# Cross attention weighed under a provisional maximum, and the last FFN tile transformed by halves

### Which function is being tuned?

```python
scores = jnp.einsum('bqd,bkd->bqk', q, k) * scale      # 256 queries, 4096 context keys + 256 new keys
attn = jax.nn.softmax(scores, axis=-1)
out = jnp.einsum('bqk,bkd->bqd', attn, v)

def act_quant(x):
    scale = 128 / jnp.clip(jnp.max(jnp.abs(x), axis=-1, keepdims=True), 1e-5)
    return jnp.clip(jnp.round(x * scale), -128, 127) / scale
intermediate = jax.nn.silu(gate) * up                  # 512 tokens x 2048
out = act_quant(fwht(intermediate)) @ ternary(w_down).T   # fwht: Walsh-Hadamard over the 2048
```

### Which lines change?

In cross attention, chunks 0 to 6 and the new keys are exponentiated under the maximum of their own scores. Chunk 0 is exponentiated and transposed between the two score tiles of chunk 7, and chunk 7 is weighed last, under the full maximum and into other PSUM banks. The sums of all others are scaled by `fade`, the exponential of the difference of the two maxima, and VectorE adds the last chunk's sums (`add_last`).

In the FFN, the last tile's butterfly steps run on VectorE alone: one step over the full width, and three steps for each half, so that transposes and transforms go by halves. ScalarE clips the tile before it (in negated form, undone when it is copied out), the last tile's maximum is taken in three pieces, and its rounding and its copy out are shared by ScalarE and VectorE. A scalar step of the scale is folded into another in all tiles.

```diff
-            api = nc.vector if hi < P else nc.gpsimd
+            api = nc.gpsimd if lo else nc.vector
...
+        def unit(p):
+            return p if p < LAST else (CPB, LAST)[p - LAST]
+
+        def place(u):
+            return (u + 1) % PU
...
-            for t in range(T4):
+            for t in range(T4 - 1):
                 pool.wait_ge(x_done, 4 * t + 4)
...
+            def weigh(b, p, blocks=None):
+                u = unit(p)
+                n = KT if u < CPB else 2
+                pe.wait_ge(pT_lo, parts(b, p))
+                if p == 0 and b:
                     pe.wait_ge(a_norm, QT)
-                for t in range(KT if u < CPB else 2):
+                sums = PL if u == LAST else PV
+                for t in blocks or range(n):
                     if u < CPB and t % 2 == 0:
                         pe.wait_ge(val_lo, 2 * (CPB * b + u) + t // 2 + 1)
...
+                            last = nc.tensor.matmul(sums[:, q, :], pT[p % 2][m][:, t, q * P:(q + 1) * P], vals,
+                                                    start=(p in (0, PU - 1) and t == 0 and j == 0),
+                                                    stop=(p >= PU - 2 and t == n - 1 and j == 2))
+                if t == n - 1:
                     last.then_inc(pv_done, 1)
...
                     pe.wait_ge(key_lo, CPB * b + j + 1)
-                    score(2 + CPB * b + j, b, kv[j % 2], CH)
-                    if b and j == CPB - 1:
+                    if b and j == 1:
+                        pe.wait_ge(a_norm, QT)
+                    if j < LAST:
+                        score(2 + CPB * b + j, b, kv[j % 2], CH)
+                    else:
+                        score(2 + CPB * b + j, b, kv[j % 2], CH, (0,))
+                        transpose_probs(b, 0)
+                        score(2 + CPB * b + j, b, kv[j % 2], CH, (1,))
+                    if b and j == LAST:
                         totals(2)
-                transpose_probs(b, 0, (0,))
-                transpose_probs(b, 0, (1,))
-                weigh(b, 0, (0,))
+                weigh(b, 0, range(0, 2))
                 transpose_probs(b, 1)
-                weigh(b, 0, (1,))
-                for u in range(1, PU):
-                    if u + 1 < PU:
-                        transpose_probs(b, u + 1)
-                    weigh(b, u)
-                    if b == 0 and u == 3:
+                weigh(b, 0, range(2, KT))
+                for p in range(1, PU):
+                    if p + 1 < PU:
+                        transpose_probs(b, p + 1)
+                    if b == 0 and p == 4:
+                        weigh(b, p, range(0, 2))
                         totals(1)
-                    if b and u == 5:
+                        weigh(b, p, range(2, KT))
+                    else:
+                        weigh(b, p)
+                    if b and p == 5:
...
+            transpose_sums(T4 - 1, (0, 1))
+            transform(T4 - 1, (0, 1))
+            transpose_sums(T4 - 1, (2, 3))
+            for h in range(2):
+                transpose_z(T4 - 2, h)
+            transform(T4 - 1, (2, 3))
+            down_product(T4 - 2)
...
+            def exponent(b, p):
+                u, final = unit(p), int(p == PU - 1)
+                if p == 0 or final:
+                    act.wait_ge(bias_ready, 2 * b + final + 1)
+                if final:
+                    for q in range(QT):
+                        nc.scalar.activation(fade[:, b, q:q + 1], rmax[:, b, 0, q:q + 1], ACT.Exp, bias=mbias[:, b, 1, q:q + 1],
+                                             scale=XSCALE).then_inc(faded, 1)
+                for q in range(QT):
                     s = sraw[:, u, q, :] if u < CPB else oraw[:, b, q, :]
-                    last = nc.scalar.activation(s, s, ACT.Exp, bias=mbias[:, b, q:q + 1], scale=XSCALE,
-                                                accum_out=rsum[:, b, q, u:u + 1])
+                    last = nc.scalar.activation(s, s, ACT.Exp, bias=mbias[:, b, final, q:q + 1], scale=XSCALE,
+                                                accum_out=rsum[:, b, q, place(u):place(u) + 1])
                 last.then_inc(probs_ready, 1)
...
+            def scale_first(b):
+                act.wait_ge(lrec, 2 * b + 2)
+                act.wait_ge(pv_done, PU * b + PU - 1)
                 for q in range(QT):
-                    nc.scalar.activation(acc[:, QT * b + q, :], PV[:, q, :], ACT.Copy, scale=lres[:, b, q:q + 1]).then_inc(a_norm, 1)
+                    nc.scalar.activation(acc[:, QT * b + q, :], PV[:, q, :], ACT.Copy, scale=fres[:, b, q:q + 1]).then_inc(a_scaled, 1)
...
                     if 1 <= j < CPB - 1:
                         keys_high(b, j + 1)
-                    if j == CPB - 1:
-                        values_high(b, 0)
+                    if j == LAST:
+                        exponent(b, 0)
+                        values_high(b, 0, (0,))
...
                         magnitudes(g - 11, g - 11)
-                exponent(b, 0, (0,))
-                probs_high(b, 0, (0,))
-                exponent(b, 0, (1,))
-                probs_high(b, 0, (1,))
+                probs_high(b, 0)
+                values_high(b, 0, (1,))
                 exponent(b, 1)
-                values_high(b, 1, (0,))
+                values_high(b, 1)
                 for u in range(PU):
                     g = 16 * b + 8 + u
                     if 1 <= u < CPB - 1:
                         values_high(b, u + 1)
+                    if u == PU - 1:
+                        scale_first(b)
                     if u >= CPB - 1 and b + 1 < B:
                         keys_high(b + 1, u - CPB + 1)
                     if u + 1 < PU:
                         probs_high(b, u + 1)
-                    if u == 0:
...
-                    act.wait_ge(pv_done, PU + 8)
+                    act.wait_ge(pv_done, PU + PU)
                     nc.scalar.copy(w0[0], KSRC[1]).then_inc(awv_hi, 1)
-                normalise(b)
             act.wait_ge(awk_loaded, 16)
             nc.scalar.copy(knT[0], awk_raw[:, :, :]).then_inc(awk_hi, 1)
             acc_high(1)
...
+            def clip(t, h):
+                act.wait_ge(z_rnd, 2 * t + h + 1)
+                act.wait_ge(zT_full, 2 * t)
+                cols = slice(h * FF // 2, (h + 1) * FF // 2)
+                nc.scalar.activation(zq[:, cols], zr[:, cols], ACT.Relu, scale=-1.0, bias=clipc[:, 0:1]).then_inc(z_ready, 1)
...
+            transform_in(T4 - 1, (0, 1))
             for h in range(2):
-                scale_round(T4 - 1, h)
+                scale_round(T4 - 2, h)
             for h in range(2):
-                z_out(T4 - 1, h)
+                clip(T4 - 2, h)
+            transform_in(T4 - 1, (2, 3))
+            for h in range(2):
+                z_out(T4 - 2, h)
+            scale_round(T4 - 1, 0)
+            z_out(T4 - 1, 0)
...
+            def maximum(b, final):
+                if final:
+                    dve.wait_ge(raw_ready, 2 * (2 + CPB * (b + 1)))
+                    nc.vector.tensor_tensor(rmax[:, b, 1, :], rmax[:, b, 0, :], cmax[:, b, :, PU - 1], ALU.max).then_inc(max_ready, 1)
+                else:
+                    dve.wait_ge(raw_ready, 2 * (1 + CPB * (b + 1)))
+                    nc.vector.tensor_reduce(rmax[:, b, 0, :], cmax[:, b, :, 0:PU - 1], AX.X, ALU.max).then_inc(max_ready, 1)
+                dve.wait_ge(max_ready, 2 * b + final + 1)
+                nc.vector.tensor_scalar(mbias[:, b, final, :], rmax[:, b, final, :], -XSCALE, None, ALU.mult).then_inc(bias_ready, 1)
...
 
             def row_sums(b):
-                dve.wait_ge(probs_ready, PN * (b + 1))
-                nc.vector.tensor_reduce(lsum[:, b, :], rsum[:, b, :, :], AX.X, ALU.add).then_inc(lsummed, 1)
-                dve.wait_ge(lsummed, b + 1)
+                dve.wait_ge(probs_ready, PU * (b + 1))
+                nc.vector.tensor_reduce(lsum[:, b, :], rsum[:, b, :, 0:PU - 1], AX.X, ALU.add).then_inc(lsummed, 1)
+                dve.wait_ge(lsummed, 3 * b + 1)
+                dve.wait_ge(faded, QT * (b + 1))
+                nc.vector.tensor_tensor(lsum[:, b, :], lsum[:, b, :], fade[:, b, :], ALU.mult).then_inc(lsummed, 1)
+                dve.wait_ge(lsummed, 3 * b + 2)
+                nc.vector.tensor_tensor(lsum[:, b, :], lsum[:, b, :], rsum[:, b, :, PU - 1], ALU.add).then_inc(lsummed, 1)
+                dve.wait_ge(lsummed, 3 * b + 3)
                 nc.vector.reciprocal(lres[:, b, :], lsum[:, b, :]).then_inc(lrec, 1)
+                dve.wait_ge(lrec, 2 * b + 1)
+                nc.vector.tensor_tensor(fres[:, b, :], lres[:, b, :], fade[:, b, :], ALU.mult).then_inc(lrec, 1)
+
+            def add_last(b):
+                dve.wait_ge(lrec, 2 * b + 2)
+                dve.wait_ge(pv_done, PU * (b + 1))
+                for q in range(QT):
+                    dve.wait_ge(a_scaled, QT * b + q + 1)
```

(123 more changed lines are left out.)

177 lines of the change are left out of this document (90 added, 87 removed).

### What does the profiler show before the change?

One profiled execution on the slowest core, in us unless ns is written; L12 is line 12 of the kernel. 1 busy time (PEld: TensorE's weight loads), 2 busy tenths in 40 slices (PEclk: granted clock), 3 DMA queues, 4 the chain that ended last, 5 costly groups with the idle time before them and its releaser, 6 DMA issues.

```text
span 445.8 us, 5830 instructions
## 1 busy us (share of the span) xinstructions
PE 411.4 (92%) x2288; PEld 324.7 (73%) x2288; DVE 332.8 (75%) x460; ACT 223.6 (50%) x335; POOL 91.1 (20%) x78
## 2 busy tenths in 40 slices
PE   6999999989989999989999999998989856899696
PEld 5888988867778888877888887887767523574573
DVE  6324599968988779767998586125897999999952
ACT  3457333357746535759767443234553533445172
POOL 3640000000000000000800515400012154762900
PEclk9999999999999999999999999999998996999989
DMA  8954047756552777827474400000000000000001
GB/s 281 404 233 166 8 182 284 282 200 258 203 190 105 278 254 297 293 95 273 157 279 160 170 1 0 1 0 0 2 2 1 0 1 1 1 25 1 24 2 47
DMA packets 9243, 57.52 MB, mean 129 GB/s; under 512 B 1024, under 2 KB 1280, under 8 KB 2688
## 3 DMA queue, kind: packets, MB, share of 16 engines
q1 hardware_dynamic: 8064, 48.76, 29.6%
q10 hardware_dynamic: 1152, 8.39, 4.8%
HBM read 56.10 MB, written 1.05 MB: 128 GB/s over the span
## 4 chain that ended last, share of the span: by engine, by line
PE 70%; DVE 21%; ACT 3%; issue 3%; DMA 1%; POOL 0%; DVEq 0%; ACTq 0%
PE ps L574 21%; PE ps L597 16%; PE ps L332 14%; DVE wst L436 3%; PE ps L584 3%; PE ps L819 2%; DVE wst L435 2%; PE ps L779 2%; DVE wst L1325 2%; DVE asum L1205 2%; PE ps L733 2%; PE ps L620 2%; DVE arena L1163 2%; PE ps L800 2%; DVE wst L1379 1%
## 5 line engine op out<-in xcount | busy, mean ns | idle before, releaser
L887 ACT CAST arena<-stage 128x1024 fp32r<-128x1024 f32 x64 | 64.2, 1049 | 74.1 <-PE ps L574 47.1
L597 PE MATMUL ps<-arena,pT 128*128 128x512 f32 x408 | 97.5, 394 | 0.4 <-DVE pT L1185 0.4
L574 PE MATMUL ps<-arena 128*128 128x512 f32 (+1 forms) x432 | 93.4, 377 | 0.0
L574 PEld LDWEIGHTS ps<-arena 128*128 128x128 f32 x432 | 77.9, 188 | 15.0
L597 PEld LDWEIGHTS ps<-arena,pT 128*128 128x128 f32 x408 | 75.3, 188 | 15.7 <-DVE pT L1185 0.7
L332 PE MATMUL ps<-arena 128*128 128x512 f32 x288 | 66.4, 390 | 0.0
L332 PEld LDWEIGHTS ps<-arena 128*128 128x128 f32 x288 | 53.8, 188 | 11.1
L357 DVE TENSOR_TENSOR arena<-ps,arena 128x512 fp32r<-128x512 f32 x24 | 16.3, 690 | 46.7 <-ACT arena L351 46.7
L1163 DVE TENSOR_TENSOR arena<-stage,arena 128x1024 fp32r<-128x1024 f32 x32 | 41.0, 1312 | 8.3 <-ACT arena L887 8.3
L520 POOL TENSOR_TENSOR arena<-wo_raw,arena 128x512 fp32r<-128x512 f32 x4 | 9.4, 2386 | 182.7 <-ACT arena L982 182.7
L779 PE MATMUL ps<-wt,stage 128*128 128x512 fp8e4 x128 | 30.7, 392 | 10.4 <-DVE wst L1379 9.6
(11 more groups left out here) (131 smaller groups left out, 576.3 us busy)
## 6 DMA issues: line engine op xcount, KB each, us to landing
stage<-in_ctxT SPq DMA_DIRECT2D x16, 1024.0 KB, 4.8
stage<-in_ctx SPq DMA_DIRECT2D x16, 1024.0 KB, 4.8
wst<-in_ffn_gate SPq DMA_DIRECT2D x4, 1024.0 KB, 11.0
wst<-in_ffn_up ACTq DMA_DIRECT2D x4, 1024.0 KB, 6.0
wst<-in_ffn_down ACTq DMA_DIRECT2D x4, 1024.0 KB, 5.0
x_sb<-in_x SPq DMA_DIRECT2D x4, 256.0 KB, 3.3
wst<-in_xattn_wq SPq DMA_DIRECT2D x2, 512.0 KB, 6.0
wst<-in_xattn_wk SPq DMA_DIRECT2D x1, 1024.0 KB, 6.1
```

Source lines behind the costliest of these rows:

```text
L574: last = nc.tensor.matmul(S[s % 2][:, q, 0:n], qT[u][:, c, b * L + q * P:b * L + (q + 1) * P], keys[v][:, c, :], start=(c == 0 and j == 0) ...
L597: last = nc.tensor.matmul(PV[:, q, :], pT[u % 2][m][:, t, q * P:(q + 1) * P], vals, start=(u == 0 and t == 0 and j == 0), stop=(u == CPB a ...
L887: nc.scalar.copy(kv[i % 2][0][:, 2 * s:2 * s + 2, :], KSRC[i % 2][:, 2 * s:2 * s + 2, :]).then_inc(kv_hi, 1)
```

### How long did it take before?

| quantity | before |
|---|---|
| time, median of 3 runs | 448.23 us (448.13 to 449.99) |
| the profiled execution's own time | 447.58 us |
| its span | 445.8 us |
| TensorE matmul busy | 411.4 us (92%) |
| VectorE busy | 332.8 us (75%) |
| ScalarE busy | 223.6 us (50%) |
| GpSimd busy | 91.1 us (20%) |
| largest shares of the chain of waits | TensorE 70%, VectorE 21% |
| granted TensorE clock, mean | 0.981 |

### What was expected?

TensorE was taken to set the pace through cross attention and VectorE to limit the last FFN tile: 448.2 - 3.5 (attention, net) - 4.5 (last FFN tile) = 440.2 us, range 437.0 to 443.8.

### Faster or slower?

Run time went down by 0.81%.

The kernel took 445.13 us (median of 20 runs, 443.17 to 448.14) against 448.67 us before (20 runs, 446.95 to 452.97): ratio 0.9919, 95% interval 0.9896 to 0.9941, so 3.5 us faster. The forecast was 440.2 us with a range from 437.0 to 443.8. The profiled execution took 445.15 us, its span 443.4 us.

What follows compares the result with a forecast made beforehand.

Steps and rivals of the forecast that it cites:

- The gain at the starts of weighing: Cross attention, both batches: scoring the last chunk hides chunk 0's softmax and splits, removing 5.5 of 6.2 us of TensorE pauses.
- a wait of 0.8 us: Cross attention, first batch: ScalarE's two casts of the next keys delay the last chunk's split by about 0.8 us.
- The cost at the end of the last batch: After attention's last batch: final value-weight cast and merge of the sums start later; VectorE's first residuals come about 1.2 us late.
- The gain in the last FFN tile: Last FFN tile: sums by halves without GpSimd, earlier scales and shared rounding and copying together save 4.5 us.
- the last maximum and scales: Last FFN tile: they come about 2.9 us earlier, as the first half's transposes and transform move ahead.
- the first half would be summed by 416.6 us: Last FFN tile, VectorE: full-width steps cost about 1.2 us; first half summed by 416.6 us, where all was ready at 422.0.
- a rounding pass of 1.2 us and half a microsecond of copying off the tail: Last FFN tile's end: rounding and copying on two engines at once save about 1.2 us and about half a microsecond.

### Why was the prediction wrong?

The direction was right and the size was not: forecast 8.0 us of gain, 440.2 us, and measured 3.5 us, 445.13 us.

**Main cause of the measured outcome.** The change takes 4.5 to 5.0 us out of the stretch from the first scores to the last weighing and gives 2.4 of them back in the output projection right behind it (3.8 where the granted clock also falls). It takes 1.5 us out of the last FFN tiles where the granted clock falls in them, as in five of the six traces of kernels that have this half, and 2.3 where it holds, as in the profiled execution. There the account is 4.7 - 3.8 + 0.5 + 2.3 = 3.6 us. With the value weights of the next stage moved to a buffer that is free earlier, and the subtraction of the query weights on GpSimd moved behind the row sums with them, the projection took 17.12 us as it had before the change, not 19.46 or 20.91, and the kernel 442.32 us. So the attention half's gain had gone into that stage, by a late buffer and slow row sums together.

**The gain at the starts of weighing: right.** It was said that TensorE's pauses of 4.1 and 2.1 us would go but for 0.7, and that a wait of 0.8 us would come before the last chunk. The pauses left are 0.13 and 0 us and the new wait is 0.71; with small waits in the scores (0.55 and 0.21 us) the net is 4.7 us, as 5.5 - 0.8 said.

**The cost at the end of the last batch: wrong, this is a step that failed.** The forecast saw the later cast of the value weights and VectorE's merge, and priced them at 1.2 us. They cost 2.4. The cast begins 1.4 us after the last weighing instead of 2.5 before its end, and the split on VectorE starts at 255.3 us, 3.3 us after the last weighing, where it had started 0.5 us before its end. The split of the transposed sums, on which the third projection tile waits, starts 7.3 us after the last weighing instead of 4.8. Two causes stand behind this, and the first alone was in the sum. The chunk that is now weighed last holds the buffer into which those weights are cast. And the new small products on the row sums, two numbers per row, took 1.05, 1.22 and 1.01 us each beside GpSimd's subtraction of the query weights, three of whose four operations took 1.29 us, against 0.16 us in the first batch, where GpSimd was idle. ScalarE waited for the last of them before it scaled the sums and could turn to the cast, which by an estimate from these rows is 1.2 of the 2.1 us of pause. The Trainium skill's page "SBUF — State Buffer", section "SBUF: two separate sides", says that a VectorE operation with two SBUF inputs and a GpSimd operation that reads SBUF lock each other out for the whole instruction. By that rule these rows agree: the reduction of the row sums, with one input, kept its 0.16 us beside GpSimd.

**The clock: not in the forecast.** Behind the new pause of 2.08 us the granted clock was 0.68 over 4.2 us, and 12 products took 4.25 us instead of 2.99: 1.3 us. Before the pause the clock stood at its full level, 2.4 GHz; 0.68 is a mean between that and the lower level, 1.2 GHz, within the stretch. With the attention half alone the same pause had no fall behind it, so this is a price that some executions pay; that the pause brings it about is likely and not shown. The 20 runs of the changed kernel spread by as much: the seven at a mean clock of 0.984 took 443.17 to 445.12 us, the five at 0.973 took 446.62 to 448.14. In which stage their clock fell is not known, as one execution alone was traced.

**The gain in the last FFN tile: wrong, and the larger miss.** The forecast was 4.5 us; the traces show 1.5 where the clock fell and 2.3 where it held. The step that failed is the last maximum and scales, said to come 2.9 us earlier. Measured from the transposes of the sums of tile 2, the tile before the last, the scales were ready after 19.4 us before and after 18.5 in the profiled execution: 1.0 us earlier, and only 0.2 (19.2 us) with the FFN half alone, where the clock fell. Three things took the rest. First, VectorE's operations were priced at 1.2 us for 1024 columns and half of that for half the columns, so that the first half would be summed by 416.6 us. Six of half the width take 3.95 us instead of 3.6, in each of the two halves: 0.7 us. One lasts 0.69 us at 512 columns and 1.22 at 1024, which fits a fixed 0.16 us and 1.04 ns a column. The Trainium skill's page "VectorE: DVE Perf Modes", section "The TRN2 errata — SBUF-src ops pay a fixed extra latency per instruction", says that the cost per instruction has such a fixed part; the rows agree, and halving the width doubles how often it is paid. Second, the residual of tile 1 stood behind the first half's sums, and it frees the bank that the second half of tile 2's transform writes: TensorE paused 1.0 us and VectorE's second maximum waited 1.07. With that residual put first the last tiles took 23.10 us instead of 24.07. Together these two put the second half's sums at 426.0 us, about 1.8 us later than the forecast's own prices would have it. The third is the clock in the tail, told below.

**Behind the scales TensorE, not VectorE, set the end.** From 426.0 us its queue held eight transposes of sums, sixteen of quantised values, the transform, the down product of tile 2 and 1.56 us of filler, with no pause before the last transposes at 434.7. The forecast took a rounding pass of 1.2 us and half a microsecond of copying off the tail, 1.7 us; from the scales to the last down product it was 6.1 us before and 4.8 after, 1.3 less. VectorE had clipped the last half by 434.0 us, 0.7 before TensorE came to it, and the filler, which before had ended just when the values were ready, now stood on the path: without it this last part took 3.6 us instead of 4.8.

**The clock in the tail** took 0.8 us where it fell: 23.29 us for the last tiles where it held, 24.03 to 24.09 where sixteen matmuls ran in 3.6 us instead of 2.0. The kernel before had a slow stretch in the same place (16 transposes in 3.41 us), but TensorE then waited 0.41 us for ScalarE's rounding all the same, and by an estimate from its rows the stretch cost it 0.1 us at most. So the change lays bare a cost that had been hidden behind another engine.

### What carries over to other kernels?

When an order is changed so that an engine finishes sooner, list which buffers the last unit now holds and what the next stage loads into them, and what the other engines do beside the new small operations: here the gain was made in one stage and half of it lost in the next, until the next stage's first weights were given a buffer that comes free sooner and GpSimd's subtraction had moved away from the row sums. Price a split operation from rows at the smaller size, and go once through the other engines' queues in order, for a residual or a filler that was harmless at its place before may stand on the new path. Where the granted clock differs between traces, compare stages of several traces before a half of the change is praised or blamed for it, and look at what waits behind the slow stretch before it is given a price.

### What did the runs show of the hardware that had not been expected?

Behind a pause of TensorE of 2.1 us the granted clock fell in two of four traces (12 products in 4.25 and 4.62 us instead of 2.9 to 3.0), and in the other two it did not (3.04 and 3.02); in the four traces without that pause there was no fall in that place. VectorE operations on two numbers per row took 1.0 to 1.2 us instead of 0.16 beside GpSimd's 128 x 512 subtractions, six to eight times as long, though they move almost nothing. A stretch in which 16 transposes took 3.41 us instead of 1.91 cost the kernel before 0.1 us at most by the estimate above, as TensorE next waited for ScalarE, while 16 transforms in 3.6 us instead of 2.0 cost the kernels with the change 0.8.
